# Layer-0 experts: from every expert on every token to 39 dispatched tiles of chosen pairs

## The edit

The chosen pairs of token and expert, 4096 in all, are placed in slots, sorted by expert, each expert's slots starting at a tile of 128. At most 39 tiles are needed, whatever the router chooses, and 39 are always computed. VectorE and TensorE work out each pair's slot, and from that, for each slot, the row to gather, the row to scatter to, and for each tile its expert, which TensorE reads into a register. GpSimd gathers six tiles ahead by indirect DMA, and scatters each result; then all come back in token order, are multiplied by their weight and added. A tile turns its 128 rows, makes two f32 products of 448 columns, is gated (ScalarE, VectorE), turned in four pieces of 112, copied by ScalarE, and goes through four f32 down products. The group scales are multiplied into the weights while these are rounded, in the first attention. The first-product weights now stand in f32, and all loops over tiles are unrolled.

```diff
-        w1T = RA.cut([P, E * F0 // 2]).bitcast(BF16)
-        w3T = RA.cut([P, E * F0 // 2]).bitcast(BF16)
+        w1T = RA.cut([P, E * F0])
         w2T = RA.cut([P, E, CF, D])
         AT_W1, AT_W3, AT_W2, AT_SMALL = 0, E * CF, 2 * E * CF, 2 * E * CF + NGR
         QALL = RA.cut([P, AT_SMALL + 20, P])
+        w3T = QALL[:, AT_W1:AT_W3, :].rearrange("p k d -> p (k d)")[:, 0:E * F0]
...
-            v.tensor_scalar(blocks, blocks, MAGIC, None, ALU.subtract).then_inc(own.sem, own.one())
+            v.scalar_tensor_tensor(blocks, blocks, MAGIC, QS[:, bass.ds(QN * i, QN)].unsqueeze(2).to_broadcast([P, QN, P]),
+                                   ALU.subtract, ALU.mult).then_inc(own.sem, own.one())
...
-            def pe(p):
-                def up(g, e):
-                    for c in range(4):
-                        j = 32 * g + 4 * e + c
-                        if not (e == 0 and c < 2):
-                            if w_gate is not None:
-                                p.wait_ge(ev["silued"].sem, base["silued"] + j - 1)
-                            p.wait_ge(ev["hidden"].sem, base["hidden"] + j - 1)
-                        bank = (c % 2) * 512
-                        for k in range(len(parts)):
-                            ins = p.matmul(m.RING[0:kf, bank:bank + 512], w_in(e, c), parts[k],
-                                           start=(k == 0), stop=(k == len(parts) - 1))
-                        if w_gate is not None:
-                            for k in range(len(parts)):
-                                ins = p.matmul(m.PS[0:kf, bank:bank + 512], w_gate(e, c), parts[k],
-                                               start=(k == 0), stop=(k == len(parts) - 1))
-                        ins.then_inc(ev["up"].sem, 1)
-
-                def down(g, e):
-                    p.wait_ge(ev["hidden"].sem, base["hidden"] + 32 * g + 4 * e + 4)
-                    if e == 0:
-                        p.wait_ge(ev["group_done"].sem, base["group_done"] + g)
-                    if e >= 2:
-                        p.wait_ge(ev["summed"].sem, base["summed"] + 8 * g + e - 1)
-                    for i in range(GROUP):
-                        for c in range(4):
-                            ins = p.matmul(m.PTP[:, (e % 2) * 512 + i * P:(e % 2) * 512 + (i + 1) * P],
-                                           m.UTE[0:kf, e % 2, c, i * P:(i + 1) * P], w_out(e, c),
-                                           start=(c == 0), stop=(c == 3))
-                    ins.then_inc(ev["down"].sem, 1)
...
-            def pool(q):
-
-                def group(g):
-                    q.wait_ge(s_whole, g + 1)
-                    q.tensor_copy(m.X3[:, 0, :], XGT[:, :]).then_inc(s_part, 1)
-                    q.wait_ge(s_part, 1)
-                    q.tensor_tensor(XGT[:, :], XGT[:, :], m.X3[:, 0, :], ALU.subtract).then_inc(s_part, 1)
-                    q.wait_ge(s_part, 2)
-                    q.tensor_copy(m.X3[:, 1, :], XGT[:, :]).then_inc(s_part, 1)
...
-        experts(KF, lambda e, c: w1T[:, e * F0 + c * KF:e * F0 + (c + 1) * KF],
-                lambda e, c: w3T[:, e * F0 + c * KF:e * F0 + (c + 1) * KF],
-                lambda e, c: w2T[0:KF, e, c, :], m.gains[:, 4:5],
-                norm_rms, 4, XIN, scales=(QS[:, AT_W1:AT_W3], QS[:, AT_W3:AT_W2]))
+        NS0 = TILES0
...
+        def place_pairs(v):
+            own = Own(v, m.own_dve)
+
+            def then(ins):
+                ins.then_inc(own.sem, own.one())
+                v.wait_ge(own.sem, own.n)
+            loaded(v, "layer0_dispatch")
+            v.tensor_tensor(CH0, SEL[:, 0, :], SEL[:, 1, :], ALU.add).then_inc(s_chosen, 1)
+            b4 = m.R2[:, 256:512].rearrange("p (k t e) -> p k t e", k=2, e=E)
+            sel4 = SEL[:, :, :].rearrange("p k (t e) -> p k t e", e=E)
+            then(v.tensor_tensor(b4, sel4, by_tile(RW[:, :]).unsqueeze(1).to_broadcast([P, 2, NT, E]), ALU.mult))
+            then(v.tensor_reduce(WK0, b4, AX.X, ALU.add))
+            then(v.tensor_scalar(WK0, WK0, m.tg[:, 4:5], None, ALU.mult))
+            v.wait_ge(s_counted, 1)
+            cnt = m.PS[:, 512:640].rearrange("p (t e) -> p t e", e=E)
+            a = [m.R1[:, 0:128].rearrange("p (t e) -> p t e", e=E), m.R2[:, 0:128].rearrange("p (t e) -> p t e", e=E)]
+            then(v.tensor_copy(a[0], cnt))
+            for k, d in enumerate((1, 2, 4, 8)):
+                x, y = a[k % 2], a[1 - k % 2]
+                v.tensor_copy(y[:, 0:d, :], x[:, 0:d, :]).then_inc(own.sem, own.one())
+                then(v.tensor_tensor(y[:, d:NT, :], x[:, d:NT, :], x[:, 0:NT - d, :], ALU.add))
...
+            for q in range(4):
+                js = slice(8 * q, 8 * q + 8)
+                v.tensor_tensor(LO0[:, js, :], lane[:, js].unsqueeze(2).to_broadcast([P, 8, P]),
+                                iota0.unsqueeze(1).to_broadcast([P, 8, P]), ALU.is_equal).then_inc(s_lo, 1)
+                if q == 0:
+                    then(v.tensor_tensor(HI0, tile.unsqueeze(2).to_broadcast([P, 2 * NT, NS0]),
+                                         iota0[:, 0:NS0].unsqueeze(1).to_broadcast([P, 2 * NT, NS0]), ALU.is_equal))
+                    v.tensor_scalar(HV0[:, :, 0, :], HI0, lane_id0, None, ALU.mult).then_inc(s_hi, 1)
+                    v.tensor_tensor(HV0[:, :, 1, :], HI0, pair_id0.unsqueeze(2).to_broadcast([P, 2 * NT, NS0]), ALU.mult)\
+                        .then_inc(s_hi, 1)
+            v.wait_ge(s_hi, 2)
...
+            v.tensor_scalar(TEXP, texp, float(E - 1), None, ALU.min).then_inc(s_listed, 1)
+            v.wait_ge(s_found, 1)
+            then(v.tensor_copy(FOUND0, m.OPS[:, 0:2 * NS0].rearrange("p (a s) -> p a s", a=2)))
...
+        def find_pairs(p):
+            p.wait_ge(s_hi, 2)
+            for j in range(2 * NT):
+                if j % 8 == 0:
+                    p.wait_ge(s_lo, j // 8 + 1)
+                ins = p.matmul(m.OPS[:, 0:2 * NS0], LO0[:, j, :], HV0[:, j, :, :].rearrange("p a s -> p (a s)"),
+                               start=(j == 0), stop=(j == 2 * NT - 1))
+            ins.then_inc(s_found, 1)
...
+        def store_rows0(q):
+            q.wait_ge(s_r["normed"], n_rows0)
+            q.dma_start(rows1.rearrange("(t p) d -> p t d", p=P), m.ROUTE_XN.rearrange("p (t d) -> p t d", d=D))\
+                .then_inc(s_rows, 16)
+        prog["sp"].append(store_rows0)
+
+        def move_pairs(g):
+            g.wait_ge(s_rows, 16)
+            g.wait_ge(s_listed, 3)
+
+            def gather(j):
+                g.indirect_dma_start(XS0[:, j, :], None, rows1[:, :],
+                                     bass.IndirectOffsetOnAxis(ap=FROM0[:, j:j + 1], axis=0)).then_inc(s_moved[j % 8], 16)
+
+            def scatter(j):
+                g.wait_ge(ev["summed"].sem, f0["summed"] + j + 1)
+                g.indirect_dma_start(back0[:, :], bass.IndirectOffsetOnAxis(ap=TO0[:, j:j + 1], axis=0),
+                                     XS0[:, j, :], None).then_inc(s_scattered, 16)
+            AHEAD0 = 6
+            for j in range(AHEAD0):
+                gather(j)
+            for j in range(NS0):
+                if j + AHEAD0 < NS0:
+                    gather(j + AHEAD0)
+                scatter(j)
+        prog["pool"].append(move_pairs)
+
+        def pairs_pe(p):
+            expert = {}
+
+            def turn_rows(j):
+                p.wait_ge(s_moved[j % 8], 16 * (j // 8 + 1))
+                if j >= 1:
+                    p.wait_ge(ev["group_T"].sem, f0["group_T"] + j)
+                p.transpose(m.TPS[:, 0:P], XS0[:, j, :], m.ident[:, :]).then_inc(ev["group_turned"].sem, 1)
+
+            def up(j):
+                u = j % 2
+                e = expert[j] = p.value_load(TEXP[0:1, j:j + 1], min_val=0, max_val=E - 1)
+                p.wait_ge(ev["group_T"].sem, f0["group_T"] + j + 1)
+                if j >= 2:
+                    p.wait_ge(ev["silued"].sem, f0["silued"] + j - 1)
+                    p.wait_ge(ev["hidden"].sem, f0["hidden"] + j - 1)
+                for bank, w in ((m.RING, w1T), (m.PS, w3T)):
+                    p.matmul(bank[:, 512 * u:512 * u + F0], XE0[:, u, :], w[:, bass.ds(e * F0, F0)], start=True, stop=True)\
+                        .then_inc(ev["up"].sem, 1)
+
+            def turn_hidden(j):
+                u = j % 2
+                p.wait_ge(ev["hidden"].sem, f0["hidden"] + j + 1)
+                if j >= 2:
+                    p.wait_ge(s_hidden_kept, j - 1)
+                for c in range(CF):
+                    ins = p.transpose(m.PTP[0:KF, 512 * u + c * P:512 * u + (c + 1) * P], HID0[:, u, c * KF:(c + 1) * KF],
+                                      m.ident[:, :])
+                ins.then_inc(s_hidden_turned, 1)
+
+            def down(j):
+                u = j % 2
+                e = expert[j]
+                p.wait_ge(s_hidden_kept, j + 1)
+                if j >= 1:
+                    p.wait_ge(ev["summed"].sem, f0["summed"] + j)
+                for c in range(CF):
```

(217 more changed lines are left out.)

127 lines of the change are left out of this document (6 added, 121 removed).

## The computation

```python
hn = rms(h, g2).reshape(T, D)              # T = 2048, D = 128
probs = softmax(hn @ w_gate.T)
tv, ti = top_k(probs, 2)
tv = tv / sum(tv)
rw = zeros((T, E)).at[arange(T)[:, None], ti].set(tv)
for e in range(E):                         # E = 8, FFN = 448
    up = silu(hn @ qgroup(w1[e]).T) * (hn @ qgroup(w3[e]).T)
    moe = moe + rw[:, e:e + 1] * (up @ qgroup(w2[e]).T)
return h + moe
x = x + tanh(g_ffn[0]) * (the above)
```

## The kernel as it stood

| what | us |
|---|---|
| median of 3 runs (lowest, highest) | 2535.22 (2533.79, 2538.80) |
| profiled execution: its time, its span | 2535.61, 2534.0 |
| TensorE, weight loads, VectorE, ScalarE, GpSimd busy | 1909.1, 1512.8, 1456.3, 870.2, 400.4 |
| mean granted clock of TensorE, as a share of full | 0.853 |
| layer 0: logits ready, first expert product, last statistics of the block | 853.1, 864.4, 1184.7 |
| layer 1: logits ready, first gather issued, first turning | 1424.3, 1452.6, 1458.9 |
| layer 1: last two scatters issued, last statistics of the block | 1515.87 and 1517.15, 1535.7 |

### One profiled run, no edit

One profiled execution on the slowest core, in us unless ns is written; L12 is line 12 of the kernel. 1 busy time (PEld: TensorE's weight loads), 2 busy tenths in 40 slices (PEclk: granted clock), 3 DMA queues, 4 the chain that ended last, 5 costly groups with the idle time before them and its releaser, 6 DMA issues.

```text
span 2534.0 us, 41180 instructions
## 1 busy us (share of the span) xinstructions
PE 1909.1 (75%) x15847; PEld 1512.8 (60%) x16010; DVE 1456.3 (57%) x3171; ACT 870.2 (34%) x1651; POOL 400.4 (16%) x291
## 2 busy tenths in 40 slices
PE   3996787767776699997998375849888888848933
PEld 3885665556565466665777363637566666637722
DVE  5885877666666444443566505654445355447765
ACT  2453433411111223322555024624443444414422
POOL 1111111111111100030111162231010111102200
PEclk9998878777878699998999597969898888869966
DMA  9000000200000000001000511000000000000000
GB/s 219 17 0 1 1 0 0 67 1 0 0 0 0 10 1 0 0 1 37 7 6 2 112 40 44 8 1 1 1 0 0 0 0 0 1 5 8 6 1 17
DMA packets 65604, 38.87 MB, mean 15 GB/s; under 512 B 20247, under 2 KB 61031, under 8 KB 65255
## 3 DMA queue, kind: packets, MB, share of 16 engines
q1 hardware_dynamic: 63975, 34.96, 5.8%
q0 software_dynamic: 1536, 2.62, 0.5%
HBM read 34.17 MB, written 5.51 MB: 16 GB/s over the span
## 4 chain that ended last, share of the span: by engine, by line
PE 50%; DVE 28%; ACT 9%; issue 7%; POOL 3%; DVEq 1%; DMA 1%; SPq 1%; ACTq 0%; POOLq 0%
PE PS L2268 5%; PE PTP L1499 5%; PE RING L2268 3%; PE RING L901 3%; PE RING L1483 3%; PE PTP L2268 3%; PE PS L1487 3%; PE TPS L2268 2%; PE PS L191 2%; DVE rs L361 2%; PE OPS L252 2%; PE RING L235 2%; ACT work_arena L322 2%; PE OPS L2268 2%; PE RING L474 1%
## 5 line engine op out<-in xcount | busy, mean ns | idle before, releaser
L391 POOL TENSOR_TENSOR work_arena<-work_arena,rs 128x1024 f32<-128x1024 f32 (+1 forms) x64 | 109.2, 1707 | 741.1 <-DVE rs L368 567.1
L1536 ACT ACTIVATE work_arena<-RING,QS 112x512 f32<-112x512 f32 x128 | 88.0, 687 | 224.3 <-PE PS L1487 224.3
L252 PE MATMUL OPS<-arena_b,work_arena 128*128 128x128 f32 x896 | 136.2, 317 | 22.4 <-ACT work_arena L306 22.4
L1573 DVE SCALAR_TENSOR_TENSOR work_arena<-PS,QS,work_arena 112x512 f32<-112x512 f32 x128 | 95.8, 750 | 98.6 <-ACT work_arena L1536 98.4
L252 PEld LDWEIGHTS OPS<-arena_b,work_arena 128*128 128x128 f32 x896 | 126.2, 226 | 41.3 <-ACT work_arena L306 28.1
L901 PE MATMUL RING<-xT,arena_b 128*128 128x128 f32 x1024 | 138.6, 293 | 4.8 <-ACT xT L283 3.6
L901 PEld LDWEIGHTS RING<-xT,arena_b 128*128 128x128 f32 x1024 | 131.3, 208 | 8.7 <-ACT xT L283 5.4
L1483 PE MATMUL RING<-work_arena,arena_a 128*112 128x512 bf16 x384 | 108.7, 393 | 29.5 <-DVE work_arena L1573 18.4
L2599 POOL TENSOR_TENSOR arena_b<-work_arena,arena_b 128x256 f32<-128x256 f32 x64 | 54.6, 879 | 479.5 <-ACT work_arena L2410 479.5
L1499 PEld LDWEIGHTS PTP<-arena_a,work_arena 112*128 112x128 f32 x1024 | 118.5, 192 | 2.8
L1499 PE MATMUL PTP<-arena_a,work_arena 112*128 112x128 f32 x1024 | 118.9, 275 | 0.0
(11 more groups left out here) (484 smaller groups left out, 4562.8 us busy)
## 6 DMA issues: line engine op xcount, KB each, us to landing
arena_a<-in_L_ffn_w SPq DMA_DIRECT2D x2, 1792.0 KB, 20.7
cx<-in_ctx SPq DMA_DIRECT2D x48, 64.0 KB, 1.8
expert_rows<-in_const_zeros SPq DMA_DIRECT2D x1, 2048.0 KB, 18.5
arena_b<-in_L_ffn_experts_inter SPq DMA_DIRECT2D x1, 2048.0 KB, 10.9
arena_a<-in_L_ffn_experts_out SPq DMA_DIRECT2D x8, 256.0 KB, 4.9
work_arena<-expert_rows SPq DMA_DIRECT2D x8, 256.0 KB, 4.7
arena_a<-in_L_ffn_w SPq DMA_DIRECT2D x8, 224.0 KB, 7.7
arena_b<-in_L_xattn_W_fused SPq DMA_DIRECT2D x1, 1088.0 KB, 5.6
```

Of the source, the lines that this page charges most:

```text
L252: ins = p.matmul(m.OPS[:, 0:128], l, r, start=(k == 0), stop=(k == len(mats) - 1))
L391: g.tensor_tensor(Pv, Pv, bk(rs), ALU.mult).then_inc(ev["probs"].sem, 1)
L1536: s.activation(m.SG[0:kf, c % 2, :], src, ACT.Silu, scale=scales[0][0:kf, 4 * e + c:4 * e + c + 1])\
L1573: v.scalar_tensor_tensor(m.UTE[0:kf, e % 2, c, :], m.PS[0:kf, (c % 2) * 512:(c % 2) * 512 + 512], scales[1][0:kf, 4 * e + c:4 * e + c + 1] ...
```

## Measured

Faster: a run takes 3.6% less time than it did.

| | before | changed |
|---|---|---|
| median (lowest, highest), us | 2536.42 (2533.79, 2538.80), 4 runs (the three of the table before and one more) | 2446.75 (2440.23, 2450.92), 4 runs |
| ratio, 95% interval | | 0.9644 [0.9621, 0.9668] |
| span of the profiled execution | 2534.0 | 2444.4 |
| TensorE, weight loads, VectorE, ScalarE, GpSimd busy | 1909.1, 1512.8, 1456.3, 870.2, 400.4 | 1763.6, 1392.0, 1381.0, 841.2, 457.9 |
| mean granted clock | 0.853 | 0.837 |

What follows compares the result with a forecast made beforehand. The prediction took the layer-0 expert stage to be bound by TensorE; placing 34, first turning 5, tiles 187 and tail 19 make 245 us against 332, 87 less, with some 7 given back: 2455 us, range 2430 to 2500.

Steps and rivals of the forecast that it cites:

- The stage was bound by TensorE: Layer-0 expert stage: TensorE busy for 295 us of 316 at a granted clock of 0.98; VectorE and ScalarE fit beside it.
- A tile costs 4.8 us, 187 us in all: Layer-0 tiles: 4.45 us of products, turnings and copy plus 0.35 us allowed make 4.8 us, for 39 tiles 187 us.
- The five turnings: TensorE within a tile: five turnings at 0.22 us each, at most 1.1 us, priced from layer 1.
- The two first products: TensorE within a tile: two products of 448 columns take 1.51 us, from layer 1's 1.08 us for two of 320.
- The four down products: TensorE within a tile: four take 0.94 us, from layer 1's 2.82 us for twelve.
- ScalarE's copy stands in the step, about 0.9 us with two handovers: Within a tile: TensorE must wait out ScalarE's 112x512 copy before the down products, 0.69 us, with two handovers about 0.9.
- 0.35 us for reading the expert's number and other waits: Within a tile: 0.35 us allowed on top of 4.45 us for reading the expert's number and other waits.
- GpSimd's two issues a tile stay behind TensorE: Layer-0 tiles: GpSimd's two issues take 2.6 us a tile, by layer 1's pitch of 1.28 us, and don't bound it.
- Placing 34 + 5 us, tail 19 us: Around the tiles: 34 us logits to first gather, 5 us to first turning, 19 us for scatter, fetching back and adding.
- 7 us given back by the weight preparation and the colder clock at the start: Against the block's gain of 87 us: colder clock at the start and changed weight preparation cost some 7 us.
- The strongest way to the other side, a clock of 0.50 and a step of 8 us: Tiles: TensorE idle a fifth of every step drops its clock to 0.50; time about 2575 us; slower given 0.05.
- a block that was put at 245 us: Layer-0 block, logits to last statistics: 34 + 5 + 187 + 19 = 245 us against 332, 87 us less.

## Review

### Why the prediction was right, and where it wasn't

**The main cause.** The time fell because the layer-0 block computes 4992 rows of token and expert (39 tiles of 128) in place of 16384 (2048 tokens times 8 experts): from logits to last statistics it went from 331.6 to 229.5 us, 102 us, against 89.7 us for the whole kernel. That the old block is paid by the row was shown with the kernel before and four of the eight experts left out: 2384.2 us against 2533.7, the block shorter by 152 us, 18.6 ns a row. Of the block's 102 us, 6.6 us can be had by the new weight preparation alone (325.0 us against 331.6 with the old form otherwise kept), but it costs 6 us ahead of the block, so that the kernel with it alone took 2538.3 us against 2533.7 and gained nothing.

**Where the rest of the possible gain went.** 11392 rows fewer, at 18.6 ns, are 212 us. Of these 81 us went into a dearer row (34.9 ns against 18.6, on 4992 rows), and 28 us into fixed parts (placing 37 and tail 18 us, against 27 us before). The row is dearer mainly by what stands around the products: the turnings take 4.4 ns a row (0.56 us for 128), and the wait for ScalarE's copy takes 11 ns with what it exposes (1.44 us a tile). The products alone cost little more: the down products 7.0 ns a row in both forms when nothing is waited for, the first products 11.7 ns in f32 against 10.2 in three bf16 passes. 212 - 81 - 28 is 103 us, the 102 of the traces.

- *The stage was bound by TensorE.* Right: it was 295 us busy of 316 before. That taking rows away took time away in proportion fits, but would fit another engine too.
- *A tile costs 4.8 us, 187 us in all.* A little high: a steady step was 4.39 us, and all tiles took 174.3 us, with the first pair of products at the colder clock (3.3 us for 1.76). The terms were off in both directions. The five turnings were put at 1.1 us and took about 0.56: their price had been read off a stretch of layer 1 in which three took 0.66 us right behind a wait for a DMA, while here four take 0.45 in a row. The two first products were put at 1.51 us from a row of layer 1, and took 1.76; with the expert's number fixed in the program they took 1.50, so the term was right for the products and the addresses came on top. The four down products were put at 0.94 us and took 1.15; with a whole step between the copy and them they took 0.89, as their weight loads and the first of the products then start under the turnings.
- *ScalarE's copy stands in the step, about 0.9 us with two handovers.* Right in kind, 0.78 us. But it was priced as a wait alone. With the down products moved one step later the kernel took 2389.8 us, 57 us less (53 by the ratios to the kernel before, as it was timed on another chip), though 0.78 us times 39 is only 30; in the traces the tiles took 120.2 us in place of 174.3. The wait also exposes what otherwise runs ahead: the start of the down products with their weight loads (0.26 us) and work with the expert's number (0.4 us).
- *0.35 us for reading the expert's number and other waits.* Too little: the reading and its addresses alone were 0.49 us a step, as with a fixed list of experts the step fell from 4.39 to 3.90 us and the kernel to 2421.6 us. Of these, 0.26 us are in the 1.76 us of the first products above, 0.11 in the 0.78 us of the wait, and 0.14 stand by themselves.
- *GpSimd's two issues a tile stay behind TensorE.* Right: GpSimd was busy for 71 us of the tiles' 172, and with a step of 2.95 us TensorE still never waited.
- *Placing 34 + 5 us, tail 19 us.* Close: 37.0 us from logits to the turning from which the path runs on, and 18.2 us from the last copying out on. The rows of layer 1, which works in the same way, carried over.
- *7 us given back by the weight preparation and the colder clock at the start.* The logits were ready 8 us later. 6 us of it is the preparation: put alone into the kernel before, it moved the attention's last output from 835.6 to 841.8 us. The reason is one operation, 0.63 us before and 1.09 us after, sixteen times, as it now reads a table of scales beside the weights. By the Trainium skill, "VectorE: DVE Perf Modes", section "Mode 2×_2P — use both read ports for one tensor", an f32 operation with one tensor source can run at two results a cycle and one with a second tensor can't; the trace agrees, at 0.63 against 1.09 us for 896 elements. The other 2 us had not been foreseen: GpSimd's preparation of layer 1's masks now runs beside the routing, and one normalisation on VectorE that takes 0.28 us took 2.0 us beside it. Within the placing one more operation, of 0.29 us, took 2.05 us in the same way. No run moved GpSimd's work away, but in the kernel before and in the one with the preparation alone, in which GpSimd doesn't do this work there, the same operations took at most 0.29 us. The colder clock was paid inside the tiles.
- *The strongest way to the other side, a clock of 0.50 and a step of 8 us.* It did not happen: TensorE was busy for 78% of the steady part, its pauses were under a microsecond, and the granted clock was 1.00. Only the placing (4.5 us busy of 37) stood at 0.50.

The predicted 2455 us against 2446.75 comes from a block that was put at 245 us and took 229.5, and from 12.6 us outside it where 7 had been allowed. The closeness is in part luck: within the tile, turnings priced 0.5 us too high made up for first products and down products priced 0.46 us too low.

### What to carry to other kernels

Price dispatch by the row twice: the rows that go, at the old form's price (here 18.6 ns), and the rows that stay, at the new form's (34.9 ns, and 24.1 ns once the down products ran a step later: 120.2 us for the same tiles). In a chain of small tiles like this one, keep a product of TensorE from following its input's copy in the same step: such a wait can cost more than its length, since weight loads and register work behind it don't run ahead; here 0.78 us of waiting cost 1.44 us a step. A number that TensorE reads for its addresses cost nothing here only where TensorE had other work ahead of it.

### What the runs showed of the hardware that was not expected

- Reading a tile's number into a register of TensorE and working out the addresses took 0.49 us a step when TensorE was waiting (4.39 against 3.90 us), and nothing that the trace shows when work stood ahead of it: in the kernel with the down products a step later, which still reads the number, TensorE was busy for 100.00 us of 100.
- Eight records of the same down products take 0.89 us behind other work and 1.15 us behind a wait.
- Pauses of 0.8 us in every 4.4 us left the granted clock at 1.00.
- Two short operations of VectorE that began while an operation of GpSimd with two inputs ran ended about 0.1 us after it: 2.00 us for one of sixteen whose median is 0.28, and 2.05 us for one that takes 0.29. A reciprocal of VectorE that began beside the second (862.70 us) kept its 0.25 us.

```profile
849.72 1.99 POOL L1533 TENSOR_TENSOR work_arena<-work_arena 128x1024 f32<-128x1024 f32 x1 [2.31 <-DMA work_arena<-in_L_ffn_b_router]
862.55 2.34 POOL L1545 TENSOR_TENSOR work_arena<-work_arena,arena_a 128x1024 f32<-128x1024 f32 x1
```

```profile
849.80 2.00 DVE L1380 TENSOR_SCALAR work_arena<-XIN,rstd 128x128 f32<-128x128 f32 x1
862.99 2.05 DVE L1403 TENSOR_TENSOR PR<-LG,rt 128x128 f32<-128x128 f32 x1
```

```profile
L1380 DVE TENSOR_SCALAR work_arena<-XIN,rstd x16: 273/278/1997, 847.4 to 853.0; 128x128 f32<-128x128 f32 x16
```

The two other kernels with the new form each have such a pair too: a normalisation of 2.0 us in both, and a two-input operation of 2.15 us (down products later) or 2.36 us (fixed list).
